# State-space layer moved to (state, channel) partitions in a two-layer decoder on 8 cores

### What does this kernel compute?

```python
dt = softplus(dt_low @ w_dt + b_dt) * (DT_MAX - DT_MIN) + DT_MIN
A = -exp(A_log)                                   # [128, 16]
def step(h, inp):                                 # h: [b, d, n]
    dA = dt[:, :, None] * A
    inp_term = einsum('bdn,bn,bd->bn', dA, B, u)  # the same for every channel d
    h = exp(dA) * h + inp_term[:, None, :]
    y = einsum('bdn,bn->bd', h, C) + Dp * u
```

### What does the change do?

- Partitions hold 16 states x 8 channels; a unit is two such groups of channels, and 8 units cover the 128 channels. The exponents of a unit come from two fp32 products of a 128 x 128 weight (zero but for the eight channels of that group) with `dt`; one exponential over both makes the decay, out of PSUM.
- The input term is then the same for all units. It is made once per half into a PSUM bank, and so are B and C, repeated over the eight channels by their folded weights. The splits into bf16 parts, their selectors (512 KB of the load) and the selector products go.
- C is multiplied in by GpSimd for seven units and DVE for one. The sum over states is 16 fp32 products with 32-column selectors, then two transposes.
- GpSimd, DVE and ScalarE build the new weights early on (`scan_masks`, `lanes`, `scan_weights`, `scan_groups`).
- 11 instead of 9 warm-up products and 27 identity products (`fill`), whose results nobody reads, stand in PE's list between calls that wait: 16 before the first attention is done, 11 between the state-space layer of half 0 and its trees.
- The lists of all engines are reordered; some of the lines are shown.

```diff
-SUMMED = 6
-HC = 4
+DG = 8
+UNITS = 8
+RATES, STATES = 3, 5
+LAST_ON_DVE = 1
 DT_MIN, DT_MAX = 0.001, 0.1
-WARM = 9
+WARM = 11
...
-        swbc_in = sb("swbc_in", [D, 32 + NS])
-        arate = sb("arate", [D, NS])
-        aslope, abase = sb("aslope", [D, NS]), sb("abase", [D, NS])
+        swbc_in = sb("swbc_in", [D, 2, NS * DG])
+        arate, arep = sb("arate", [D, NS]), sb("arep", [D, NS * DG])
+        lane, lane_of = sb("lane", [128, DG]), sb("lane_of", [128, HQ, DG])
+        adec, gather = sb("adec", [D, HQ, NS * DG]), sb("gather", [128, HQ * 40])
         bqs, ybks = sb("bqs", [D, 1]), sb("ybks", [D, 1])
         fnb_neg = sb("fnb_neg", [128, 1])
         eps = sb("eps", [128, 1])
+        warm = sb("warm", [128, 1])
+        adecs, group = sb("adecs", [D, HQ, HQ * NS * DG]), sb("group", [128, HQ])
...
-        uT, za, sp, spu = (part(pt_room, i * T) for i in range(4))
-        yacc = part(pt_room, 4 * T, 2 * T)
-        ic = part(pt_room, 6 * T, 2 * T, NS)
-        icr = part(attn_room, 0, 2 * T, NS)
-        icm = halves("icm", [NS, 2 * T], BF16)
-        ic3 = halves("ic3", [128, 2 * T], BF16)
-        bsb = part(attn_room, 2 * T, T, NS)
+        uT, za, dt, dtu, yT = (part(pt_room, i * T) for i in range(5))
+        bc = part(pt_room, 6 * T, 2 * T)
         four = [scan_room[:, h * 16 * T:(h + 1) * 16 * T] for h in range(HALVES)]
-        bara, hs = ([[f[:, (i * 2 + s) * 2 * T:(i * 2 + s + 1) * 2 * T] for s in range(2)] for f in four] for i in range(2))
-        hc = [[f[:, (4 + s) * 2 * T:(5 + s) * 2 * T] for s in range(HC)] for f in four]
+        bara = [[f[:, s * 2 * T:(s + 1) * 2 * T] for s in range(RATES)] for f in four]
+        hs = [[f[:, (RATES + s) * 2 * T:(RATES + s + 1) * 2 * T] for s in range(STATES)] for f in four]
         hid = [[f[:, (12 + i) * T:(13 + i) * T] for i in range(4)] for f in four]
...
+            def fill(h, i, at):
+                MM(P[h][i][:, at:at + 128], ident, ident, start=True, stop=True)
...
-                MM(P[h][3][0:32 + NS, 0:T], swbc_in[:], xT[h][:], start=True, stop=True).then_inc(ssm_ps[h], 1)
+                for i in range(2):
+                    m = MM(P[h][3][:, i * T:(i + 1) * T], swbc_in[:, i, :], xT[h][:], start=True, stop=True)
+                m.then_inc(ssm_ps[h], 1)
             def ssm_inp(h):
-                pe.wait_ge(rates_ready, 1)
-                pe.wait_ge(u_sb[h], 1)
-                MM(P[h][1][0:NS, 0:T], abase[:], uT[h][:], start=True, stop=False)
-                pe.wait_ge(spu_ready[h], 1)
-                MM(P[h][1][0:NS, 0:T], aslope[:], spu[h][:], start=False, stop=True).then_inc(inp_ps[h], 1)
-            def ssm_state(h, p):
-                if p == 0:
+                pe.wait_ge(scan_dve, SD_AREP)
+                pe.wait_ge(dtu_ready[h], 1)
+                MM(P[h][1][:, 0:T], arep[:], dtu[h], start=True, stop=True).then_inc(inp_ps[h], 1)
+            def ssm_rates(h, u):
+                two, g = divmod(u, HQ)
+                if u == 0:
+                    pe.wait_ge(groups_ready, 1)
+                    pe.wait_ge(dt_ready[h], 1)
+                if u == 1:
+                    pe.wait_ge(bc_sb[h], 1)
+                if u >= 2:
+                    pe.wait_ge(rate_exp[h], u - 1)
+                for i in range(2):
+                    m = MM(P[h][(0, 3)[u % 2]][:, i * T:(i + 1) * T], adecs[:, g, (2 * two + i) * 128:(2 * two + i + 1) * 128], dt[h], start=True, stop=True)
+                m.then_inc(rate_ps[h], 1)
+            def ssm_gather(h, two):
+                if two == 0:
+                    pe.wait_ge(scan_consts, SC_GATHER)
                     pe.wait_ge(ic_ready[h], 1)
-                if p == 1:
-                    pe.wait_ge(ic_ready[h], 2)
-                if p >= 2:
-                    pe.wait_ge(hs_ready[h], p - 1)
+                    pe.wait_ge(hc_pool[h], HQ)
+                else:
+                    pe.wait_ge(hc_pool[h], UNITS - LAST_ON_DVE)
+                    pe.wait_ge(hc_dve[h], LAST_ON_DVE)
                 for i in range(2):
-                    at = P[h][p % 2][:, i * T:(i + 1) * T]
-                    if p == 0:
-                        m = MM(at, sel_first[:, i * 128:(i + 1) * 128], ic[h][:, 0:T], start=True, stop=True)
-                    else:
-                        m = MM(at, sel3[:, 2 * p + i, :], ic3[h][:, 0:T], start=True, stop=True)
-                m.then_inc(ic_ps[h], 1)
-                if p == 0:
-                    pe.wait_ge(bits_in, 16)
-                    pe.wait_ge(c_split[h], 2)
-                if p >= 2:
-                    pe.wait_ge(hc_ready[h], p - 1)
-                for i in range(2):
-                    m = MM(P[h][2 + p % 2][:, i * T:(i + 1) * T], sel3[:, 2 * p + i, :], ic3[h][:, T:2 * T], start=True, stop=True)
-                m.then_inc(ic_ps[h], 1)
-            def ssm_out(h, n):
-                last = NS // 2 - SUMMED
-                if n == 0:
-                    pe.wait_ge(hs_ready[h], NS // 2 - 1)
-                    pe.wait_ge(y_acc[h], 1 + SUMMED)
-                    src = yacc[h]
-                else:
-                    pe.wait_ge(hc_ready[h], SUMMED + n)
-                    src = hc[h][(SUMMED + n - 1) % HC]
-                for b in range(G):
-                    for i in range(2):
-                        m = MM(cols(P[h][0], b), src[:, i * T + b * S:i * T + (b + 1) * S], ident,
-                               start=(n + b + i == 0), stop=(n == last and i == 1), skip_group_check=True)
-                if n == last:
-                    m.then_inc(y_ps[h], 1)
+                    for g in range(HQ):
+                        q = 2 * two + i
+                        m = MM(P[h][1][32 * g:32 * g + 32, 0:T], gather[:, 32 * q:32 * q + 32],
+                               hs[h][(HQ * two + g) % STATES][:, i * T:(i + 1) * T],
+                               start=(q == 0), stop=(q == HQ - 1), skip_group_check=True)
+                m.then_inc(yT_ps[h], 1)
+            def ssm_turn(h):
+                pe.wait_ge(yT_ready[h], 1)
+                for b in range(G):
+                    m = TR(cols(P[h][0], b), cols(yT[h], b), ident)
+                m.then_inc(y_ps[h], 1)
...
-            moe_experts(0, 2); moe_experts(0, 3); scores(1, 5); scores_turn(1, 4); values(1, 0); scores(1, 6)
-            turn(0, 3); scores_turn(1, 5); ssm_in(0); scores(1, 7); scores_turn(1, 6); ssm_inp(0); scores_turn(1, 7)
-            ssm_state(0, 0); values(1, 1); ssm_state(0, 1); ssm_state(0, 2); ssm_state(0, 3); mlp_in(1)
-            ssm_state(0, 4); ssm_state(0, 5); ssm_state(0, 6); mlp_out(1); ssm_state(0, 7); ssm_out(0, 0)
-            ssm_out(0, 1); turn(1, 2); ssm_out(0, 2); moe_logits(1); moe_experts(1, 0); moe_experts(1, 1)
-            moe_experts(1, 2); turn(0, 4); moe_experts(1, 3); att_scores(0, 0); att_turn(0, 0); att_out(0, 0)
...
+            warm_up(); turn(0, 0); fill(0, 3, 0); fill(0, 3, 0); fill(0, 3, 0); turn(1, 0); fill(0, 3, 0)
+            fill(0, 3, 0); attn0_qkv(0); attn0_qkv(1); fill(1, 3, 0); fill(0, 3, 0); fill(0, 3, 0); fill(0, 3, 0)
+            fill(0, 3, 0); fill(0, 3, 0); fill(1, 3, 0); fill(0, 3, 0); fill(1, 3, 0); fill(1, 3, 0); attn0_kv(0)
+            fill(1, 3, 0); attn0_mix(0); ctx_hk(0); ctx_hv(0); attn0_out(0); ctx_ak(0); attn0_kv(1); ctx_av(0)
...
+            scores_turn(1, 6); ssm_in(0); scores_turn(1, 7); ssm_rates(0, 0); ssm_inp(0); ssm_rates(0, 1)
+            values(1, 1); ssm_rates(0, 2); ssm_rates(0, 3); mlp_in(1); ssm_rates(0, 4); mlp_out(1); ssm_rates(0, 5)
+            ssm_rates(0, 6); ssm_gather(0, 0); turn(1, 2); ssm_rates(0, 7); fill(1, 3, 256); fill(1, 3, 256)
+            moe_logits(1); moe_experts(1, 0); ssm_gather(0, 1); fill(1, 3, 256); ssm_turn(0); moe_experts(1, 1)
+            fill(0, 1, 256); moe_experts(1, 2); moe_experts(1, 3); fill(0, 1, 256); turn(0, 4); att_scores(0, 0)
+            fill(0, 1, 256); fill(0, 1, 256); att_turn(0, 0); fill(0, 1, 256); fill(0, 1, 256); att_out(0, 0)
+            fill(0, 1, 256); fill(0, 1, 256); turn(1, 3); ssm_in(1); turn(0, 5); tree_nodes(0); tree_hidden(0, 0)
+            ssm_rates(1, 0); ssm_inp(1); ssm_rates(1, 1); ssm_rates(1, 2); tree_hidden(0, 1); tree_mask(0, 0)
+            ssm_rates(1, 3); tree_mask(0, 1); tree_sel(0); ssm_rates(1, 4); ssm_rates(1, 5); tree_leaves(0, 0)
+            tree_hidden(0, 2); tree_mask(0, 2); tree_leaves(0, 1); tree_hidden(0, 3); tree_mask(0, 3)
+            tree_leaves(0, 2); tree_hidden(0, 4); ssm_gather(1, 0); ssm_rates(1, 6); ssm_rates(1, 7); tree_mask(0, 4)
...
+            def lanes():
+                dve.wait_ge(pack_in["attn_in"], 16)
+                V.tensor_reduce(group[:], ident.rearrange("p (g w) -> p g w", g=HQ), AX_X, ALU.add)
+                V.tensor_reduce(lane[:], ident.rearrange("p (g d) -> p d g", d=DG), AX_X, ALU.add).then_inc(scan_dve, 1)
             def scan_rates():
                 dve.wait_ge(arate_ready, 1)
-                V.tensor_scalar(aslope[:], arate[:], -(DT_MAX - DT_MIN), None, ALU.mult)
```

(217 more changed lines are left out.)

151 lines of the change are left out of this document (42 added, 109 removed).

### What does the profiler show before the change?

One profiled execution on the slowest core, in us unless ns is written; L12 is line 12 of the kernel. 1 busy time (PEld: TensorE's weight loads), 2 busy tenths in 40 slices (PEclk: granted clock), 3 DMA queues, 4 the chain that ended last, 5 costly groups with the idle time before them and its releaser, 6 DMA issues.

```text
span 194.9 us, 3728 instructions; the slowest of 8 cores (188.4 to 194.9 us)
## 1 busy us (share of the span) xinstructions
PE 165.2 (85%) x1054; PEld 118.0 (61%) x1054; DVE 120.6 (62%) x301; ACT 74.0 (38%) x187; POOL 34.3 (18%) x42
## 2 busy tenths in 40 slices
PE   6496589999999959947899558998999999999970
PEld 6236466777776624624595344475797977777860
DVE  0069748758876884897865954599864443312344
ACT  0302342534335037775212235676503543132312
POOL 8146270010000002035600102025521000000000
PEclk9859999999999996985558965799999999999997
DMA  4999999910000000000000000000000000000001
GB/s 102 267 318 335 333 309 368 343 55 0 3 0 0 5 0 0 3 0 2 2 0 2 0 5 0 0 0 0 3 0 2 3 2 0 0 3 0 0 3 54
DMA packets 2771, 12.29 MB, mean 63 GB/s; under 512 B 224, under 2 KB 1248, under 8 KB 1984
## 3 DMA queue, kind: packets, MB, share of 16 engines
q1 hardware_dynamic: 2752, 12.05, 19.2%
HBM read 11.79 MB, written 0.26 MB: 62 GB/s over the span
## 4 chain that ended last, share of the span: by engine, by line
PE 60%; DVE 19%; issue 13%; ACT 3%; DMA 2%; DVEq 1%; POOL 1%; SPq 0%; ACTq 0%; POOLq 0%
PE bank L516 10%; PE bank L334 7%; PE bank L534 6%; PE bank L462 4%; PE bank L542 4%; PE bank L378 3%; PE bank L342 3%; DVE experts L841 3%; DVE ln_r L789 3%; PE bank L522 3%; DMA pack_attn_in<-in_attn_in 2%; DVE experts L848 2%; DVE attn_room L676 2%; PE bank L259 2%; PE bank L354 2%
## 5 line engine op out<-in xcount | busy, mean ns | idle before, releaser
L516 PE MATMUL bank<-xT,trees 128*128 128x256 f32 x96 | 29.0, 386 | 0.0
L884 DVE TENSOR_SCALAR experts<-bank,pack_scan 128x256 f32<-128x256 f32 x24 | 11.6, 481 | 18.5 <-PE bank L522 18.2
L841 DVE TENSOR_TENSOR_SCAN experts<-experts,bank 128x512 f32<-128x512 f32 x16 | 19.3, 1214 | 2.1 <-PE bank L439 1.8
L1079 ACT ACTIVATE experts<-pt,abase,aslope 128x254 f32<-128x254 f32 x32 | 17.7, 592 | 6.9 <-DVE experts L841 6.8
L1106 ACT ACTIVATE experts<-bank,pack_scan 128x256 f32<-128x256 f32 x24 | 11.3, 472 | 23.6 <-PE bank L522 23.5
L534 PE MATMUL bank<-experts,trees 128*128 128x256 f32 x64 | 19.8, 391 | 0.5 <-DVE experts L884 0.5
L1197 POOL TENSOR_TENSOR pt<-pt,experts 128x512 f32<-128x512 f32 x12 | 15.2, 1267 | 28.1 <-DVE experts L848 28.1
L516 PEld LDWEIGHTS bank<-xT,trees 128*128 128x128 f32 x96 | 17.4, 194 | 2.7 <-issue 0.8
L334 PE MATMUL bank<-kblk,qrow 128*128 128x512 f32 x32 | 16.9, 613 | 0.5 <-DVE qrow L710 0.5
L998 ACT ACTIVATE pt<-bank 128x512 f32<-128x512 f32 x16 | 9.5, 596 | 14.4 <-PE bank L354 7.9
L715 DVE TENSOR_REDUCE mx<-bank 128x4 f32<-128x512 f32 x16 | 10.9, 684 | 4.5 <-PE bank L334 4.4
(11 more groups left out here) (192 smaller groups left out, 291.2 us busy)
## 6 DMA issues: line engine op xcount, KB each, us to landing
experts<-in_experts SPq DMA_DIRECT2D x2, 2048.0 KB, 18.4
trees<-in_trees SPq DMA_DIRECT2D x1, 3072.0 KB, 34.1
pack_bits<-in_bits SPq DMA_DIRECT2D x1, 1376.0 KB, 25.4
pack_heads<-in_heads SPq DMA_DIRECT2D x1, 643.5 KB, 8.6
pack_attn_mix<-in_attn_mix SPq DMA_DIRECT2D x1, 640.0 KB, 7.1
pack_mlp<-in_mlp SPq DMA_DIRECT2D x1, 521.0 KB, 10.3
pack_scan<-in_scan SPq DMA_DIRECT2D x1, 461.5 KB, 22.1
xin<-in_x SPq DMA_DIRECT2D x2, 128.0 KB, 3.4
```

What stands on the lines that cost most here:

```text
L516: MM(P[h][k % 2][:, 0:T], fw1[:, f, c, :], xT[h][:], start=True, stop=False)
L841: V.tensor_tensor_scan(hs[h][p % 2], bara[h][p % 2], P[h][p % 2][:], 0.0, ALU.mult, ALU.add).then_inc(hs_ready[h], 1)
L884: V.tensor_scalar(hid[h][k % 4], P[h][k % 2][:, 0:T], fb1[:, k:k + 1], 0.0, ALU.add, ALU.max).then_inc(hid_dve[h], 1)
L1079: A(by_seq(bara[h][p % 2][:, i * T:(i + 1) * T])[:, :, 1:], by_seq(sp[h])[:, :, 1:], ACT.Exp, scale=aslope[:, n:n + 1], bias=abase[:, n:n ...
```

### How long did it take before?

| | |
|---|---|
| time, 3 runs | median 195.48 us (195.0 to 196.43) |
| profiled execution | span 194.9 us, slowest core (188.4 to 194.9 over the cores; granted clock 0.897 on it, 0.950 on the fastest) |
| busy | PE 165.2 us (85%), DVE 120.6 (62%), ACT 74.0 (38%), POOL 34.3 (18%) |
| chain that ended last | PE 60%, DVE 19%, issue 13%, ACT 3% |
| PE busy by stretch | 40 to 60 us: 19.98; 90 to 105: 12.58; 105 to 120: 9.84; 120 to 135: 14.19; 135 to 150: 14.46; 150 to 165: 14.98; 165 to 180: 15.00 |
| granted clock by stretch | 0 to 12: 0.83; 12 to 24: 0.88; 60 to 75: 0.93; 75 to 90: 0.84; 90 to 105: 0.55; 105 to 120: 0.79; 120 to 135: 0.86; else 1.00, at the end 0.91 |
| half 0 | state-space pairs to about 104 us, its attention and layernorms to 119, first tree product at 121 |
| end | last tree product 187.5, last attention sum 188.6 to 189.2, last statistics 190.4, last normalization 191.3 to 191.9, then the store |

### What happened to the run time?

Change in run time: -6.1%.

The kernel after takes 183.39 us against 195.24 us, a ratio of 0.9391 (95% interval 0.9297 to 0.9485), 11.9 us less. The profiled execution spans 181.1 us on its slowest core. Its eight cores lie between 179.9 and 181.1 us, at granted clocks of 0.982 to 0.994; before they lay between 188.4 and 194.9 us at 0.896 to 0.950. The 183.39 us is the median of four executions, 182.31, 182.65, 184.14 and 200.5 us, the last of them disturbed; the other three have a median of 182.65. So differences to 183.39 are up to 0.7 us larger by that median, and the spans of the cores are the firmer measure.

A forecast was written before the change was run, and what follows sets the result against it. Half 0's low-clock chain, paced by DVE, was taken to bound about 75 to 120 us, PE's tree work the rest; 195.5 - 8 + 2 - 1.5 (clock, waits) - 1.5 (end) - 0.5 (start fills) = 186 us, range 181 to 192.

The forecast's parts named there:

- clock terms: Fills should hold the clock up before half 0's trees, unsized; a better clock from 120 to 135 us about repays PE's 2 us.
- DVE paces the state-space layer of half 0: Half 0, about 75 to 120 us: seven C products (4.7 us) and splits (2.4) leave DVE, 1.5 come in; net some 5.5.
- 8 us off the arrival of half 0 at its trees: Up to half 0's trees: DVE relief, a short gather for the closing sum, half 1's mixture earlier and fills save 8 us.
- TensorE pays 2 us for half 1's wider products: Half 1's layer: PE work rises from 8.4 to 10.5 us, about repaid by better clock and fewer DVE waits.
- The end is 1.5 us shorter: Program end: less work behind the last product, since half 0 is stored earlier; 1.5 us saved.
- Fills in the first attention give 0.5 us: Start of the kernel: fills in the first 24 us save about 0.5 us.
- The time is that of the slowest core: Half 0's chain from about 75 to 120 us was taken at a low clock, 0.55 in one stretch.
- moving half 1's mixture ahead of the sum: Before half 0's closing sum: half 1's mixture moves ahead of it, an unsized part of the 8 us.

### Why was the prediction right in its total and wrong in how it was made up?

The prediction was 186 us (181 to 192), and 183.39 was measured. Its main claim was that the new layout relieves DVE, and its clock terms were small. The relief is there, but more than half of the gain needs the 27 products with the identity whose results nobody reads (fills), which keep TensorE's clock up. Four kernels show it, by the mean span of their cores (old with fills: 28 cores at their usual clock, out of six executions in which other cores ran at 0.82 to 0.87 and which gave no time):

| mean span, us (time) | without fills | with fills |
|---|---|---|
| old layout and order | 191.2 (195.24) | 189.0 |
| new layout and order | 188.0 (191.54) | 180.3 (183.39) |

**The main cause is that two things work together: of 10.9 us of mean span, new layout and order alone give 3.2, fills alone 2.2, and the remaining 5.5 come only with both.** Taken out of the new kernel, the fills cost 8.2 us of time; put into the old one, they gave 2.2 of mean span. So no single share of the 11.9 us can be called the clock's or the layout's.

- *DVE paces the state-space layer of half 0, and giving its products with C to GpSimd and dropping the bf16 splits saves some 5.5 us.* Right in size. From the layer's first product to its closing sum the cores took 29.4 us before and 24.3 with the new layout and order and no fills, 5.1 less; with fills in both it is 29.3 against 23.7. That DVE sets the pace is shown for the products with C: put back on DVE with nothing else changed, they made the layer 26.8 us instead of 23.7 and the time 190.0 instead of 183.4. 3.1 of their 4.7 us of DVE time came back in the layer. Fills alone left the old layer as long as it was, while the granted clock from 90 to 105 us was 0.89 on three of four cores. The splits weren't tested alone.
- *8 us off the arrival of half 0 at its trees, the fills being a part that got no size of its own.* Too small, and this is where the total was mis-sized. On the slowest core the first tree product came at 120.2 us before and at 109.1 after, 11.1 earlier; 9.6 of it lie behind the layer's first product (47.2 against 37.6 us). The stretch from the closing sum to the trees took 16.2 us before, 16.0 with new layout and order without fills, 14.9 in the old kernel with fills, and 13.3 with both. The trace shows the clock's part: without fills the granted clock was 0.66 from 105 to 120 us on the slowest core and the first products of half 1's layer took 1.19, 1.06 and 1.91 us; with them it was 1.00 and they took 0.67, 0.59 and 1.03. Ahead of them the engine had done short products with waits of 0.5 to 1.6 us for ScalarE and DVE between them. By the Trainium skill, "TensorE: Matmul & The Clock Gate", section "Part 1: The HAM clock gate", the array has two clocks, half and full rate, and it is activity that releases the lower; these rows agree, in both directions.
- *TensorE pays 2 us for half 1's wider products, repaid by a better clock and fewer waits.* The net is about as said without fills and better with them; the price itself wasn't isolated. From the first tree product to the end the cores took 73.6 us before and 74.1 with the new layout and order. With fills it was 72.8 in the old kernel and 72.0 in the new one. The better clock didn't come with the layout; the eleven fills between the layer and the trees brought it (72.1 us with these alone).
- *The end is 1.5 us shorter, as half 0 is finished before.* This step missed: the end is as long as it was. From the last product to the end of the span it was 5.4 us before and 5.4 after, and from the last tree product 6.8 on both. Before, half 1's last sum began 0.88 us behind the start of that product, after, 0.79, so half 0's work had held it up by 0.1 us at most. The table on the kernel before took half 0's last sum and normalization for the last ones.
- *Fills in the first attention give 0.5 us.* Too small in this kernel. With the sixteen fills there and two warm-up products taken out the time was 185.15 us, so they give 1.8; the first product of the cross-attention's scores came at 27.8 us in the mean instead of 25.7. In the old kernel they gave nothing at that point (27.7 us on all eight cores, 27.6 without), though the eight input products took 2.3 us from first start to last on every core there too, where before three of eight cores had taken 3.8 to 4.6. So these products alone don't account for the gain, and why it needs the new kernel stays open.
- *The time is that of the slowest core.* The prediction took its durations and the clock of 0.55 in the layer from that one core. Five of the eight stood at 0.89 there, and they took 26.7 to 29.3 us for the layer where the slow three took 30.7 to 30.9. Before, the fastest core took 188.4 us and the slowest 194.9; after, 179.9 and 181.1. The fastest gained 8.5 us, the slowest 13.8, and 5.3 us of it is the spread. Without fills the new kernel's cores lay 3.5 us apart.
- *The reordering was given the 1.5 us at the end, for storing half 0 earlier, and an unsized share of the 8, for moving half 1's mixture ahead of the sum.* It is not an extra but a condition. With the new layout in the old order of calls, without fills, the kernel took 206.39 us against 191.54 in the new order. At one place a product of the last unit stood behind the other half's MLP on TensorE, and the scan waited for it.

The total was 9.5 us off the time against 11.9 measured. Up to half 0's trees the forecast took off 8.5 us, start included, and the slowest core gained 11.1; from there on it took off 1.0, and that core gained 2.7 although the 1.5 at the end weren't there. That the forecast came so near is luck in part: the term of the end stood in for some of the clock's larger part.

Where the layout's 5.1 us went without fills, in the means: 1.2 back ahead of the layer (from the first scores product to the layer 44.4 us before, 45.6 in every run with the new lists), 0.5 from the trees on and 0.5 to a later start, while 0.2 more came in behind the sum; about 3.2 of mean span are left. The 1.2 come with the new order of calls, since the new layout in the old order took 44.4; which call costs them wasn't tested.

What stays open: the time of the old kernel with fills, since each of its six executions had cores at 0.82 to 0.87, and why fills and the new lists give so much more together than apart. By stretch, those 5.5 us lie about 2.2 ahead of the first scores, 0.5 in the layer, 1.4 behind its sum and 1.3 from the trees on.

### What carries over to other kernels?

Look at the granted clock of every core and stretch before pricing a dependent chain: where TensorE does little between waits and the clock is below 1.00, a few products without a reader in those waits can be worth more than the rewrite of a stage, here 6.4 us for eleven. What they are worth depends on the kernel around them: the full set gave 7.7 us of mean span in the new kernel and 2.2 in the old one, so measure such a pair of changes in all four combinations before dividing the gain. Price their gain not only where they stand but in the dense work behind them and in the slowest core. A new layout whose work goes to other engines needs in-order lists made anew before it is judged: in the old order it was 5.7% slower than no change at all.

### What did the runs show of the hardware?

- An exponential over 508 elements of PSUM took 592 ns, as long as one over 254 elements from SBUF with scale and bias per partition before (L1079 in the page before, also 592 ns). Half the calls were half the ScalarE time (17.7 us before, 9.4 after), which the prediction had not counted on.
- GpSimd's product of 512 elements per partition took 1268 ns where DVE took 0.67 us, about 1.9 times. The Trainium skill, "GPSIMD Engine Reference", section "4.1 Engine selection", states about twice for operations of two inputs; the trace agrees. That was fast enough beside scans of 1.21 us: the second half of half 0's gather waited last for DVE's own product with C, not for GpSimd's.
- Whether the input products of the first attention ran at the full or the low clock differed from core to core of one execution without start fills (2.3 or up to 4.6 us), and not with them.
